# Score products of the small attentions: zero-padded key blocks and all 128 rows of the array

### What does this kernel compute?

```python
# layer 0 (HD = 8, 32 heads, 8 key heads); x and ctx are 4 x 256 x 256
scores = jnp.einsum('bkgld,bksd->bkgls', q, k) * scale
attn = jax.nn.softmax(scores + encoder_attention_mask[:, :, None, :, :], axis=-1)
out = jnp.einsum('bkgls,bksd->bkgld', attn, v)
...
# layer 1 (HD = 16, 16 heads), twice: on itself, then on the context
scores = jnp.einsum('bhqd,bhkd->bhqk', q, k) / jnp.sqrt(jnp.float32(HD))
scores = scores * mask - 10000.0 * (1.0 - mask)
probs = jax.nn.softmax(scores, axis=-1)
return jnp.einsum('bhqk,bhkd->bhqd', probs, v)
```

### What does the change do?

The keys leave `st`. A tile `k_pad` holds four blocks of 128 rows, zeroed once by GpSimd at the start; block j gets the key rows of one head at the rows where that head's queries lie, and zeros stay elsewhere. The queries of a group stay in a tile of their own, `q_st`, three buffers deep. Each score product now runs over all 128 rows: query rows of the other heads meet zeros. In layer 0 all groups share the four blocks, one for each j; in layer 1 a block is used by every second group. The reads back from `scr` become four DMAs of queries for each group and four small ones of keys for each j of a group (before: five for each group); the bytes are the same. A group's first unit of each j waits for the keys of its block.

```diff
-    st = sbt(scope, "st", [P, NS, 2, 4, S], F32R)
+    k_pad = sbt(scope, "k_pad", [P, 4, 4, S], F32R)
+    q_st = sbt(scope, "q_st", [P, NS, 4, S], F32R)
...
+    def key_block(gi, j):
+        return j if gi < GI[1, 0, 0] else 2 * j + gi % 2
...
-            def stacks(gi):
+            def query_rows(gi):
                 a, b, m = GROUPS[gi]
                 if gi >= NS:
                     sp.wait_ge(score_done, LASTU[GROUPS[gi - NS]] + 1)
                 sp.wait_ge(scr_st[b][m], 64 * (a + 1))
-                for part, kinds in ((0, slice(0, 2)), (1, slice(0, 4, 3)), (3, slice(2, 4))):
-                    sp.dma_start(st[part:P:4, gi % NS].bitcast(F32),
-                                 scr[b, m, :, kinds]).then_inc(stack_ld[gi % NS], 16)
-                for x, kd in ((0, 2), (1, 1)):
-                    sp.dma_start(st[2:P:4, gi % NS, x].bitcast(F32),
-                                 scr[b, m, :, kd]).then_inc(stack_ld[gi % NS], 16)
+                for part in range(4):
+                    sp.dma_start(q_st[part:P:4, gi % NS].bitcast(F32),
+                                 scr[b, m, :, 0 if part < 2 else 2]).then_inc(qst_ld[gi % NS], 16)
+
+            def key_rows(gi, j):
+                a, b, m = GROUPS[gi]
+                blk, hd = key_block(gi, j), HDS[a]
+                if key_use(gi, j) > 1:
+                    sp.wait_ge(score_done, key_last(gi, j) + 1)
+                else:
+                    sp.wait_ge(k_zero, 1)
+                sp.wait_ge(scr_st[b][m], 64 * (a + 1))
+                r0 = 4 * hd * j
+                for part in range(4):
+                    sp.dma_start(k_pad[r0 + part:r0 + 4 * hd:4, blk].bitcast(F32),
+                                 scr[b, m, hd * j:hd * (j + 1), 1 + 2 * (part % 2)]).then_inc(kst_ld[blk], 16)
...
             for gi, x in enumerate(GROUPS):
+                there = [t for t in table if t[1:4] == ("spill", x[0], x[1])][0][0] + 0.1 * (1 + x[2])
                 free = LASTU[GROUPS[gi - NS]] + 1 if gi >= NS else -1
-                there = [t for t in table if t[1:4] == ("spill", x[0], x[1])][0][0]
-                table.append((max(free, there + 0.1 * (1 + x[2])), "stack", gi))
+                table.append((max(free, there), "queries", gi))
+                for j in range(GS[x[0]]):
+                    table.append((max(key_last(gi, j) + 1, there + 0.01 * (1 + j)), "keys", gi, j))
...
                     if j == 0 and g == 0:
-                        t.wait_ge(stack_ld[gi % NS], 80 * (gi // NS + 1))
+                        t.wait_ge(qst_ld[gi % NS], 64 * (gi // NS + 1))
+                    blk = key_block(gi, j)
+                    if g == 0:
+                        t.wait_ge(kst_ld[blk], 64 * key_use(gi, j))
...
-                    kr = 4 * HDS[a]
-                    rows = slice(kr * j, kr * (j + 1))
                     for qt in range(2):
-                        mm = nc.tensor.matmul(PS[:, s % 2, qt * S:(qt + 1) * S], st[rows, gi % NS, 0, g, qt * P:(qt + 1) * P],
-                                              st[rows, gi % NS, 1, g, :], start=True, stop=True)
+                        mm = nc.tensor.matmul(PS[:, s % 2, qt * S:(qt + 1) * S], q_st[:, gi % NS, g, qt * P:(qt + 1) * P],
+                                              k_pad[:, blk, g, :], start=True, stop=True)
...
+            nc.gpsimd.memset(k_pad[:].bitcast(F32), 0.0).then_inc(k_zero, 1)
             for b in range(B):
                 nc.gpsimd.memset(v_win[:, b], 0.0).then_inc(win_zero, 1)
```

More of the change, by code:

```diff
@@ L154, in end_of, with key_use, key_last @@
         return LASTU[a, b, 1]
+    def key_block(gi, j):
+        return j if gi < GI[1, 0, 0] else 2 * j + gi % 2
+    KEY_USES = [(gi, j) for gi, x in enumerate(GROUPS) for j in range(GS[x[0]])]
+    def key_use(gi, j):
+        k = KEY_USES.index((gi, j))
+        return sum(key_block(*x) == key_block(gi, j) for x in KEY_USES[:k + 1])
+    def key_last(gi, j):
+        k = KEY_USES.index((gi, j))
+        users = [x for x in KEY_USES[:k] if key_block(*x) == key_block(gi, j)]
+        return max(i for i, u in enumerate(UNITS) if (GI[u[0:3]], u[3]) == users[-1]) if users else -1
     small = ExitStack()
@@ L228, in program @@
     scr_st = [[sem(f"scr_st{b}_{m}") for m in range(2)] for b in range(B)]
-    stack_ld = [sem(f"stack_ld{i}") for i in range(NS)]
+    qst_ld = [sem(f"qst_ld{i}") for i in range(NS)]
+    kst_ld = [sem(f"kst_ld{i}") for i in range(4)]
+    k_zero = sem("k_zero")
     ones_ready = sem("ones_ready")
@@ L376, in spill @@
                         gp = GI[a - 1, b, m]
-                        sp.wait_ge(stack_ld[gp % NS], 80 * (gp // NS + 1))
+                        sp.wait_ge(qst_ld[gp % NS], 64 * (gp // NS + 1))
+                        for j in range(GS[a - 1]):
+                            sp.wait_ge(kst_ld[key_block(gp, j)], 64 * key_use(gp, j))
                 for m in range(2):
@@ L424, in _ @@
                     spill(row[2], row[3])
-                elif row[1] == "stack":
-                    stacks(row[2])
+                elif row[1] == "queries":
+                    query_rows(row[2])
+                elif row[1] == "keys":
+                    key_rows(row[2], row[3])
                 elif row[1] == "mask":
```

### What does the profiler show before the change?

The page is one execution under the profiler, slowest core; times in us unless marked ns, Lnnn a source line. Parts: engine busy times, 40 slices in busy tenths (PEclk is TensorE's granted clock), DMA queues, the critical chain, the costliest instruction groups (busy, mean ns, idle before and its releaser), DMA issues.

```text
span 2082.3 us, 41274 instructions
## 1 busy us (share of the span) xinstructions
PE 1930.8 (93%) x13220; PEld 1636.5 (79%) x13220; DVE 1427.7 (69%) x3922; ACT 1321.5 (63%) x3622; POOL 654.3 (31%) x776
## 2 busy tenths in 40 slices
PE   4999999998779999997999998899999979999988
PEld 3766656565578998986999997779999968999977
DVE  2767798889546666666666665766666666666655
ACT  2988888878536666664666665366666646666642
POOL 1122233323313333341433332133433414333311
PEclk7999999988889999999999999999999999999999
DMA  5521132423010010010100100100010000100000
GB/s 148 157 72 56 54 117 73 124 69 107 1 59 21 22 33 28 20 35 7 41 21 20 38 23 6 59 21 22 21 40 20 21 21 28 35 20 22 24 1 21
DMA packets 70223, 89.94 MB, mean 43 GB/s; under 512 B 6578, under 2 KB 64578, under 8 KB 68547
## 3 DMA queue, kind: packets, MB, share of 16 engines
q1 hardware_dynamic: 70082, 88.20, 14.3%
HBM read 74.54 MB, written 13.63 MB: 42 GB/s over the span
## 4 chain that ended last, share of the span: by engine, by line
PE 60%; DVE 7%; ACT 3%; issue 1%; POOL 0%; ACTq 0%
PE PS L1430 17%; PE PS L1446 9%; PE PS L1459 9%; PE PS L1370 8%; PE PS L1344 8%; PE PS L1359 4%; PE PS L1535 2%; PE PS L1417 1%; DVE vr_lo L1872 1%; ACT vr_hi L1588 1%; DVE gb_lo L1990 1%; DVE gb_hi L2001 1%; PE PS L1464 0%; DVE kf L1818 0%; DVE nmaxb L1905 0%
## 5 line engine op out<-in xcount | busy, mean ns | idle before, releaser
L1609 ACT ACTIVATE shared<-PS,nmaxb 128x257 f32<-128x257 f32 x512 | 238.6, 473 | 79.9 <-DVE nmaxb L1905 79.8
L703 ACT ACTIVATE pr<-sm,nmax 128x256 f32<-128x256 f32 x512 | 253.9, 500 | 37.6 <-DVE nmax L1017 36.8
L1738 POOL TENSOR_TENSOR shared<-shared,rsb 128x512 f32<-128x512 f32 x256 | 266.8, 1042 | 0.1
L1736 POOL TENSOR_TENSOR p_key<-shared,rsb 128x2 f32 (+1 forms) x256 | 49.4, 193 | 628.5 <-DVE rsb L1910 628.5
L1596 ACT ACTIVATE pT_hi<-PS 128x512 fp32r<-128x512 f32 x256 | 153.3, 599 | 146.2 <-PE PS L1359 144.9
L588 PE MATMUL PS<-ident,pr 128*128 128x128 f32 x1024 | 183.2, 306 | 15.7 <-ACT pr L703 14.3
L1883 DVE TENSOR_TENSOR pT_lo<-PS,pT_hi 128x512 fp32r<-128x512 f32 x256 | 174.9, 683 | 21.8 <-ACT pT_hi L1596 21.8
L1905 DVE TENSOR_REDUCE nmaxb<-PS 128x2 f32<-128x514 f32 x256 | 174.8, 683 | 0.1
L575 PE MATMUL PS<-st 32*128 32x256 f32 (+1 forms) x512 | 136.1, 348 | 35.5 <-DMA st<-scr 17.4
L1446 PE MATMUL PS<-pT_hi,vr_hi 128*128 128x256 f32 x512 | 156.1, 305 | 14.0 <-DVE vr_lo L1872 8.8
L588 PEld LDWEIGHTS PS<-ident,pr 128*128 128x128 f32 x1024 | 117.1, 150 | 59.4 <-ACT pr L703 33.3
(11 more groups left out here) (254 smaller groups left out, 6137.0 us busy)
## 6 DMA issues: line engine op xcount, KB each, us to landing
st<-scr SPq DMA_DIRECT2D x72, 256.0 KB, 3.3
scr<-qk SPq DMA_DIRECT2D x96, 128.0 KB, 2.4
stage_k<-in_wk SPq DMA_DIRECT2D x32, 256.0 KB, 3.4
stage_q<-in_wq SPq DMA_DIRECT2D x32, 256.0 KB, 4.1
stage_v<-in_wv SPq DMA_DIRECT2D x32, 256.0 KB, 4.3
stage_o<-in_wo SPq DMA_DIRECT2D x32, 256.0 KB, 2.7
st<-scr SPq DMA_DIRECT2D x48, 128.0 KB, 3.6
mst<-in_w SPq DMA_DIRECT2D x4, 1024.0 KB, 6.2
```

The costliest lines, as they stand in the source:

```text
L703: e = nc.scalar.activation(pr[:, i % 4, qt * S:(qt + 1) * S], sm[:, i % 3, qt * S:(qt + 1) * S], ACT.Exp, bias=nmax[:, i % 4, qt:qt + 1], ...
L1609: e = nc.scalar.activation(pb[:, sl, qt, 0:S + 1], PS[:, 2 * (s % 2) + qt, 0:S + 1], ACT.Exp, bias=nmaxb[:, sl, qt:qt + 1], accum_out=sumb ...
L1738: nc.gpsimd.tensor_tensor(pb[:, sl, :, 0:S], pb[:, sl, :, 0:S], rsb[:, sl, :].unsqueeze(2).to_broadcast([P, 2, S]), ALU.mult).then_inc(nor ...
```

### What were the times without the change?

| what | value |
|---|---|
| median of 3 runs (lowest, highest) | 2077.55 us (2076.92, 2083.19) |
| the profiled execution | 2084.09 us, span 2082.3 us |
| TensorE matmul busy | 1930.8 us, 93% of the span |
| VectorE / ScalarE / GpSimd busy | 1427.7 / 1321.5 / 654.3 us |
| mean granted TensorE clock of the span | 0.956 |
| first and last score product of the small attentions start at | 38.5 us and 533.9 us |

### Did it help?

Change in run time: -1.3%.

The changed kernel took 2051.24 us (median of 4 runs, 2049.7 to 2053.4) against 2077.24 us before (4 runs, 2076.46 to 2083.19): ratio 0.9869, 95% interval 0.9849 to 0.989, 1.3% faster. The profiled execution has a span of 2049.4 us, 32.9 us less than the one of before, which was a long one of its kernel (2084.09 us, 7 us over the median).

A forecast was written before the change was run, and what follows sets the result against it. In the small attentions TensorE was taken as nearest to a bound, ScalarE and VectorE not far behind at about 86%. 2077.5 - 8 (clock) + 1 (key reads at the start) gave about 2070 us, range 2050 to 2086 us.

The forecast's parts named there:

- the low clock was what the stretch waited for: Small attentions, 450 to 455 us: TensorE busy throughout, clock at 0.50, VectorE 2.92 of 5 us; everything waits for the clock.
- the rows might bring the full clock back sooner: Small attentions: array-filling score products may restore 2.4 GHz sooner; of about 98 us at 1.2 GHz, ceiling 25 us, likely -8 us.
- a full-row pair costs TensorE the same 0.43 us as one over 32 rows: Score pairs in the small attentions: same 256 columns streamed, so 0.43 us start to start either way; direct gain 0.
- The start and the key reads: First score product, already waiting 17.39 us: key reads stand behind two groups' queries, about +1 us once; later reads hide.
- the prediction's strongest case for a slower kernel: Clock ignores rows; small key reads arrive half a microsecond late at some 25 of 64 block changes: about 2090 us; slower 0.20.

### Why was the prediction right about the way and the range, and where its steps missed?

**The main cause.** The gain of 26 us (2077.24 to 2051.24 us, ratio 0.9869) is TensorE's clock. With score products over 32 or 64 rows it often sat at 1.2 GHz in the small attentions; with 128 rows it did so half as long: 98.5 us before and 49.8 us after, between 104 and 545 us. On TensorE alone, rounds of a pair and four transposes that began at 1.2 GHz stayed there for over 80 us with pairs over 32 or 64 rows, and were at 2.4 GHz after 3.8 us with pairs over 128. With only the rows put back, and everything else of the change kept, the kernel took 2085.08 us, 1.0021 of the kernel before timed beside it. The size fits as well: over the whole span the mean granted clock of 0.956 and 0.971 makes some 64 us less at half clock, by estimate 32 us of TensorE's time, and the two profiled executions differ by 32.9 us.

**That the low clock was what the stretch waited for: right.** The prediction read it off a stretch in which TensorE counted as busy throughout, the clock was 0.50 and VectorE had little to do. The start of the kernel shows the same in both traces: from the first score product to full clock it took about 12 us before the change and about 4.5 us after. The Trainium skill, "TensorE: Matmul & The Clock Gate", Part 1, "What's actually happening", says that the clock is set by how busy the engine has been recently. By that the trace agrees only if busy is not what the profile's column counts: 75.00 of 75 us busy at 0.50 in a burst with 32 rows, and 39.55 of 50 us at 1.00 in one with 128.

**That the rows might bring the full clock back sooner: right, and put too low.** The prediction took 25 us as the ceiling, half of what TensorE would save if all 98 us vanished, because VectorE and ScalarE would bound, and a third of that, 8 us, as likely. This is the term that was mis-sized; it measured about 28 us, of which the later start took 1.8 and 26 us were left. About half of the half-clock time went, not a third, and the runs show no discount for the other engines: 49 us less at half clock is, by estimate, 24 us of TensorE's work, and some 4 us more came from the quicker start. The 86% busy time behind that discount was that of the busier engine in each stretch (ScalarE 178.53 of 208 us, VectorE 202.97 of 233); the other had 157.17 and 193.56 us. In the stretch at half clock on which the prediction leaned, VectorE was busy 2.92 and ScalarE 3.05 of 5 us. That TensorE's time can count in full is also seen from the other side: with the rows put back and one more full-row product ahead of each pair, TensorE was busy 205.16 of 208 us, and 0.12 us more in each of 256 units went with about 30 us (2113.66 us, 1.0169 of the kernel before). That 2051.24 us still fell into the range, 1.2 us above its lower end of 2050, was in part luck: with its ceiling of 25 us the prediction's own sum goes down to 2053.5 us.

**That a full-row pair costs TensorE the same 0.43 us as one over 32 rows: wrong, though next to nothing hung on it.** Without waits it handed over after 0.32 us and the transposes after 0.35 instead of 0.58, so that a unit without waits takes 0.67 us instead of 1.01. The row that the prediction leaned on, in which a full-row output product starts 0.20 us before its successor, was misread: that is the distance from a full-row product to the first product on a part of the rows, a boundary of the very kind that the change removes. The weight loads are what moved: on TensorE alone and at full clock a round of a pair and four transposes took 1.02 us with pairs over 32 rows and 0.68 us with 128, and the weights of the first transpose started to load together with it in the one and 0.11 us ahead of it in the other. The Trainium skill, "TensorE: Matmul & The Clock Gate", "Why this matters for your kernels", says that a single product over 32 rows takes the time of one over 128. For the product alone the trace comes near that: in two such rounds the second product of the pair started 0.23 us after the first with 32 rows and 0.21 us after it with 128. The rest of the 0.34 us lies in the transposes and at the changes between them and the pair.

**What that overlap was worth: nothing that could be measured.** With all 128 rows and TensorE made to wait for its own transposes ahead of each pair, the median distance between pairs with only transposes between was 1.07 us in layer 0 (1.02 before, 0.83 in the changed kernel), and the kernel took 2052.3 us, 0.9863 of the kernel before, with the clock of the changed kernel. The same wait on 32 and 64 rows gave 2094.31 us. In the changed kernel TensorE was busy 178.81 of 208 us and ScalarE 185.88, and part of what the overlap saved became waits: between 38 and 312 us TensorE waited 7.1 us for ScalarE's probabilities before the change, 15.2 us after it, and 3.1 us with 128 rows and the wait for its own transposes. That wait leaves the overlap in place where other work stands between transposes and pair, so a share of a few microseconds for it is not excluded.

**The start and the key reads: about right.** The first score product came at 40.3 us instead of 38.5, 1.8 us later where 1 us was forecast. The many small key reads, the prediction's strongest case for a slower kernel, were awaited once, at the start, and never after.

**What stays open.** What about a product on a part of the rows keeps the clock down was not tried further: whether it is the idle part of the array, the change between partial and full rows, or that rounds with such products take longer, so that less work falls into the same time. On TensorE alone full rows also made the rounds shorter (1.26 to 1.30 against 1.77 us at 1.2 GHz), so those bursts do not decide. The kernel with 128 rows and the wait speaks against the length alone: its steps of 1.07 us are no shorter than the 1.02 us before, and its clock stayed up; but that holds for 129 of 254 steps. One full product in a round with a pair over 32 rows did not bring the clock back, nor did 64 rows. Also open is why 4.3 us of the difference of the two profiles lie after the small attentions, which the change does not touch; the profiled execution of before was a long one, 7 us over the median of its kernel.

### What carries over to other kernels?

Where TensorE works on products over a part of its rows and the granted clock shows 0.50 in stretches in which it counts as busy, try full rows, with zeros if need be: here it cost TensorE no time (0.67 us for a unit without waits instead of 1.01) and the kernel took 1.3% less. Before pricing such a change, look at whether the other engines run slack in the half-clock stretches; if they do, half of the half-clock time that goes is the gain, as it was here. A handover time is only evidence for full rows if both its neighbours have full rows.

### What did the runs show of the hardware that was not expected?

- The same rounds kept either clock, in one run each: rounds on 32 rows without waits held 2.4 GHz for 65 us when they began there, and 1.2 GHz for 85 us when they began there. With 0.25 us of idle time in each round they fell from 2.4 to 1.2 GHz within 5 us, where rounds on 128 rows with the same idle time stayed at 2.4 GHz.
- 64 rows are no half-way: begun at 1.2 GHz, rounds with pairs over 64 rows stayed there throughout (80 us), and with 64 rows in every score product the kernel took 2081.96 us, 1.0004 of the kernel before.
- Between fp32 transposes over all rows, a pair over 32 or 64 rows takes 0.34 us more per round at full clock (1.01 against 0.67) than a pair over 128, for the same columns.
